# Start of self-attention: one rotation from GpSimd to VectorE, and two VectorE jobs in another order

### What does this kernel compute?

```python
x = x + xattn(layernorm(x), ctx_512, ...)
# self-attention
h = layernorm(x)
q = (h @ wq).reshape(B, T, 16, 32)
lat = h @ w_down                        # 256 wide
k = (lat @ wk_up).reshape(B, T, 16, 32)
v = (lat @ wv_up).reshape(B, T, 16, 32)
q, k = rope(q, cos, sin), rope(k, cos, sin)
#   rope: x1, x2 = even, odd elements of a head
#   out = stack([x1 * c - x2 * s, x1 * s + x2 * c])
scores = einsum('bqhd,bkhd->bhqk', q, k) / sqrt(32)
# pages of 128 keys, T = 32: every key is allowed
x = x + einsum('bhqk,bkhd->bqhd', softmax(scores), v).reshape(B, T, 512) @ wo
x = x + moe(layernorm(x), Wr, W1, W2, W3)   # top 2 of 8 experts
```

### Which lines change?

VectorE computes the rotated queries of tile 0 into `qr`, through the same scratch tiles `part_cos` and `part_sin`; GpSimd's list leaves that rotation out and begins with the keys of tile 0. The semaphore `gA` is raised four times for it as before, now by VectorE. In VectorE's list the statistics of tile 3 stand ahead of the first `turn_heads`, and Wo's low part behind it.

```diff
@@ VectorE (dve)
+                def rotate_first():
+                    aQ.wait(dve, 0, "done")
+                    heads, pair = "p (h d) -> p h d", "p (h f e) -> p h f e"
+                    dve.tensor_tensor(part_cos[:].rearrange(heads, h=NH), qraw[:].rearrange(heads, h=NH),
+                                      rope_t[:, 0, :].unsqueeze(1).to_broadcast([P, NH, HD]), ALU.mult).then_inc(gA.sem, 1)
+                    for e in range(2):
+                        dve.tensor_tensor(part_sin[:].rearrange(pair, h=NH, e=2)[:, :, :, e],
+                                          qraw[:].rearrange(pair, h=NH, e=2)[:, :, :, 1 - e],
+                                          rope_t[:, 1, :].rearrange("p (f e) -> p f e", e=2)[:, :, e].unsqueeze(1)
+                                          .to_broadcast([P, NH, HD // 2]), ALU.mult).then_inc(gA.sem, 1)
+                    gA.wait(dve, 0, "q3")
+                    dve.tensor_tensor(qr[:], part_cos[:], part_sin[:], ALU.add).then_inc(gA.sem, 1)
+
                 low(0)
                 latents(0)
                 statistics(vN, gN, 2, st6, mv)
                 w.low(dve, 2)
+                rotate_first()
                 low(1)
                 latents(1)
-                w.low(dve, 3)
+                statistics(vN, gN, 3, st6, mv)
                 dve.wait_ge(c_set, 8)
                 turn_heads(0)
+                w.low(dve, 3)
                 low(2)
-                statistics(vN, gN, 3, st6, mv)
@@ GpSimd (pool)
                 power(vN, gN, aN, 2, mv, rstd, shift)
-                rotate(0, aQ, qraw, qr, "q")
+                gA.next = gA.names.index("k1")
                 rotate(0, aK, kraw, kr, "k")
                 power(vN, gN, aN, 3, mv, rstd, shift)
                 rotate(1, aQ, qraw, qr, "q")
```

### Where does the old version spend its time?

The page is one execution under the profiler, slowest core; times in us unless marked ns, Lnnn a source line. Parts: engine busy times, 40 slices in busy tenths (PEclk is TensorE's granted clock), DMA queues, the critical chain, the costliest instruction groups (busy, mean ns, idle before and its releaser), DMA issues. The chain is left out here.

```text
span 1498.8 us, 39481 instructions
## 1 busy us (share of the span) xinstructions
PE 1436.7 (96%) x14944; PEld 1284.1 (86%) x14944; DVE 1087.7 (73%) x1941; ACT 807.3 (54%) x1525; POOL 544.1 (36%) x814
## 2 busy tenths in 40 slices
PE   7999999999999999998899998799999999999998
PEld 6888888888888888876788787688999999999997
DVE  3677777777677776775567686797887878787885
ACT  4666666666666666654333434345555555555452
POOL 1222222222222222234866877453332333334232
PEclk9999999999999999999999999799999999999999
DMA  6301101100001100100001104179877878787871
GB/s 238 126 26 30 30 22 28 28 23 27 28 22 28 28 28 22 30 9 1 31 31 38 38 31 156 59 216 317 270 262 256 274 252 268 261 279 244 289 255 46
DMA packets 130733, 174.10 MB, mean 116 GB/s; under 512 B 16953, under 2 KB 89337, under 8 KB 130626
## 3 DMA queue, kind: packets, MB, share of 16 engines
q1 hardware_dynamic: 120242, 145.56, 30.1%
q0 software_dynamic: 10384, 27.05, 5.0%
HBM read 157.18 MB, written 19.06 MB: 118 GB/s over the span
## 5 line engine op out<-in xcount | busy, mean ns | idle before, releaser
L2215 DVE TENSOR_TENSOR split<-raw,split 128x1024 fp32r<-128x1024 f32 x204 | 242.3, 1220 | 6.6 <-ACT split L2155 4.0
L52 PE MATMUL bank<-split_xT,split 128*128 128x256 f32 x768 | 217.1, 283 | 0.4
L54 PE MATMUL bank<-split_xT,split 128*128 128x256 f32 x768 | 216.2, 282 | 0.0
L53 PE MATMUL bank<-split_xT,split 128*128 128x256 f32 x768 | 216.1, 281 | 0.0
L2155 ACT CAST split<-raw 128x1024 fp32r<-128x1024 f32 x202 | 203.2, 1048 | 5.9 <-DMA raw<-in_L_ffn_W_dram 4.0
L596 ACT ACTIVATE Pr<-xa_s,nmax 128x257 f32<-128x257 f32 x256 | 118.7, 473 | 125.1 <-DVE nmax L696 125.1
L2175 ACT ACTIVATE sl<-bank 128x256 f32<-128x256 f32 x115 | 44.2, 384 | 241.8 <-PE bank L54 232.8
L52 PE MATMUL xa_s<-split,split 128*128 128x258 f32 x512 | 150.6, 294 | 1.9 <-DVE split L628 1.9
L52 PEld LDWEIGHTS bank<-split_xT,split 128*128 128x128 f32 x768 | 145.5, 189 | 6.6 <-issue 2.5
L53 PEld LDWEIGHTS bank<-split_xT,split 128*128 128x128 f32 x768 | 145.6, 190 | 3.2
L53 PE MATMUL xa_s<-split,split 128*128 128x258 f32 x512 | 145.8, 285 | 0.0
(11 more groups left out here) (314 smaller groups left out, 3918.5 us busy)
## 6 DMA issues: line engine op xcount, KB each, us to landing
raw<-in_L_ffn_W_dram SPq DMA_DIRECT2D x207, 512.0 KB
raw<-in_ctx_dram SPq DMA_DIRECT2D x64, 256.0 KB, 2.6
out_dram<-x_res SPq DMA_DIRECT2D x16, 256.0 KB
xs<-xn SPq DMA_DIRECT2D x16, 256.0 KB
x_res<-in_x_dram SPq DMA_DIRECT2D x1, 3584.0 KB, 19.0
VL<-v_last_rows SPq DMA_DIRECT2D x128, 2.0 KB, 1.5
raw_o<-in_L_xattn_Wo_dram SPq DMA_DIRECT2D x1, 1024.0 KB, 6.5
raw_q<-in_L_xattn_Wq_dram SPq DMA_DIRECT2D x1, 1024.0 KB, 9.6
```

What stands on the lines that cost most here:

```text
L52: pe.matmul(out, lh, rh, start=start, stop=False)
L53: pe.matmul(out, ll, rh, start=False, stop=False)
L54: return pe.matmul(out, lh, rl, start=False, stop=stop)
L2215: vW.done(dve.tensor_tensor(lo, raw, hi.bitcast(F32), ALU.subtract), f"p{c}{q}")
```

### How long did it take before?

| | before |
|---|---|
| median of 3 runs | 1499.35 us (1497.35 to 1503.95) |
| profiled execution, its time | 1500.6 us |
| profiled execution, its span | 1498.8 us |
| granted TensorE clock, mean | 0.988 |
| TensorE (PE) busy | 1436.7 us (96%) |
| VectorE (DVE) busy | 1087.7 us (73%) |
| ScalarE (ACT) busy | 807.3 us (54%) |
| GpSimd (POOL) busy | 544.1 us (36%) |

### Did it help?

Run time stayed within half a per cent, down by 0.34%.

| | before | after |
|---|---|---|
| median | 1501.55 us (20 runs) | 1496.44 us (20 runs) |
| lowest to highest | 1497.35 to 1507.99 us | 1492.48 to 1502.35 us |
| profiled execution, its time | 1500.6 us | 1494.64 us |
| profiled execution, its span | 1498.8 us | 1492.9 us |
| granted TensorE clock, mean | 0.988 | 0.990 |

The ratio is 0.9966, 95% interval 0.9955 to 0.9976. Of 1501.55 us that is 5.1 us less, between 3.6 and 6.8. The change is faster, by less than half a per cent.

What follows compares the result with a forecast made beforehand. GpSimd was taken to set the pace at self-attention's start, TensorE nearly everything behind. Gains of 2.0 and 0.5 + 1.0 + 1.0 us, less 0.2, made 4.3: 1499.35 to 1495.0 us, 8 in 10 between 1491.0 and 1498.8.

Steps and rivals of the forecast that it cites:

- GpSimd bounds the start: Start of self-attention: GpSimd hardly rests from the first rotation on, and TensorE waits behind it, about 6 us by 731 us.
- VectorE has room for the rotation: Tile 0's queries: VectorE, idle 3.50 us there, rotates them in about 2.7 us; the keys' rotation starts 2 us sooner.
- The low part of tile 1 comes up to 0.5 us later, cost 0.2 us: VectorE's list: low(1) comes up to 0.5 us later behind the added rotation, taking 0.2 us off the gain.
- Wo's subtraction stretches GpSimd's part_sin (the two sine products) by 2 us, and only moves: Moving the 2.29 us subtraction frees tile 0's keys of 2 us but puts them on tile 1's queries.
- GpSimd lead by about 4.5 us: After Kt is ready near 701.9 us, GpSimd leads by about 4.5 us, which lets TensorE gain at later waits.
- TensorE collects 2.0 us first and 2.5 later: TensorE's 2.0 us wait for tile 0's turned keys goes, then 0.5 + 1.0 + 1.0 us more from later waits.
- three later waits: TensorE's waits after the one for the turned keys were to give 0.5, 1.0 and 1.0 us.
- Kept to the end: The 4.3 us gain lasts to the kernel's end, since TensorE bounds nearly everything behind.
- The clock of the stage's end: Strongest way to slower: shifted work meets 5 us more of low clock, giving 1502 us; slower by over 0.5% had 0.04.

### Why was the prediction right?

The forecast was 1495.0 us, 4.3 us under the 1499.35 known then. The medians of 20 runs each are 1501.55 before and 1496.44 after, 5.1 us apart (3.6 to 6.8). The time came out 1.4 us over the forecast: the base of 3 runs lay 2.2 us under that of 20, and the gain was 0.8 us larger than forecast. The cause is that GpSimd gets through its list 4.73 us sooner when it reaches the queries of tile 1, and TensorE, which waited for its results, is sooner by the same amount.

**GpSimd bounds the start: held, and it is the main cause.** The claim was that GpSimd hardly rests at the start of self-attention and TensorE waits behind it. In the kernel before, GpSimd has one rest of note ahead of tile 1's queries, 2.41 us for tile 3's statistics. TensorE waits 2.01 us for the turned keys of tile 0, 0.87 for the low part of tile 2's latents, 1.28 ahead of the first projection and 1.34 for the normalized input of the experts' choice, all late through GpSimd. With the change GpSimd starts tile 1's queries 4.73 us sooner, and TensorE is 4.72 us sooner where it weights tile 1's values by their probabilities (times counted in each trace from the first matmul of the latents). With one rotation put back on GpSimd behind the keys of tile 0, one whose result nothing uses, the first scores stayed early and yet only 0.22 us of the 4.72 were left; that kernel took 1501.19 us beside 1502.50 for the one before.

**VectorE has room for the rotation: held, with a term too large.** It was forecast at 2.7 us, with the queries ready at 696.5 us and the keys' rotation starting 2 us sooner. It took 2.10 us, and the keys started 2.44 us sooner (2.83 on the clock, less 0.39 by which that execution came early). The 128x512 passes took 0.69 us, as forecast, and both halves together 0.76. The broadcast table cost nothing: the product with it and the sum without it both took 0.69 us. The Trainium skill, "VectorE: DVE Perf Modes", section "The TRN2 errata — SBUF-src ops pay a fixed extra latency per instruction", gives (N+151)/0.96 ns for a float32 tensor_tensor add, 691 ns for N = 512. The trace agrees with 0.69 us. GpSimd's product and sum of the same size took 1.29 and 1.27 us, so the rotation is worth about 4.6 us there and 2.1 on VectorE.

**The low part of tile 1 comes up to 0.5 us later, cost 0.2 us: missed.** It came at the same time (696.40 us before; 696.01 + 0.39 after), since it waits for ScalarE's high part, which ended 0.52 us behind VectorE's rotation. The term of 0.2 us is zero.

**Wo's subtraction stretches GpSimd's part_sin (the two sine products) by 2 us, and only moves: held.** The part_sin fell from 3.75 to 1.78 us. The stall met the shift of tile 3's layer norm, 2.37 us for 0.27, and not the rotation of tile 1's queries as forecast; since the shift stands right ahead of it in GpSimd's list, the queries were held up all the same. Putting the subtraction back ahead of the turns, with the rotation and the early statistics kept, changed little: 1497.45 us, 4.5 us faster than before (2.6 to 6.5), against 5.1 (3.6 to 6.8). The times do not tell the two apart. In the traces the old place costs 0.50 us at the first scores and 0.09 us at tile 1's weighted values.

**The early statistics: not weighed.** The prediction had GpSimd lead by about 4.5 us. The steps that it priced give only 2 us of this, the earlier start of the keys; Wo's stall merely moved, and the statistics had no term. So the 4.5 us were near the measured 4.73, but their working does not carry them. In the traces the 4.73 us are 2.44 from the earlier start of the keys and 2.41 from the wait for tile 3's statistics, which is gone, while the stall of Wo's subtraction, 1.97 us taken off the part_sin and 2.10 put on the shift, nearly cancels. The place of the statistics was a condition of the gain. With the rotation on VectorE but the old order, GpSimd idled 5.22 us for tile 3's statistics, and the kernel took 1500.01 us, 2.1 us faster by the ratio (0.2 to 4.2). With the new order and the rotation left on GpSimd it took 1499.07 us, 1.8 us faster (-0.3 to 3.8). The intervals of the halves just touch that of the whole, so the times alone would not settle it; in the traces GpSimd's leads, 1.56 and 2.23 us, add up to 3.8 where both together give 4.73. The rotation frees GpSimd, and the early statistics let it go on.

**TensorE collects 2.0 us first and 2.5 later: held, a little small.** It collected 2.08 us at the first scores, 3.56 at the first residual and 4.72 at tile 1's weighted values, so 2.64 later. Of the three later waits, forecast to give 0.5, 1.0 and 1.0 us, that for the low part of tile 2's latents gave 0.29, that ahead of the first projection went altogether (1.28), and that for the normalized input of the experts' choice gave 1.16. Of the first 0.58 us stays: TensorE's own latents end, then ScalarE casts (0.37 us) and VectorE subtracts (0.42), while TensorE has 0.6 us of transposes to do.

**Kept to the end: held.** 4.47 us are there at the stage's last residual, and 5.1 in the medians. Single traces vary here: with the rotation alone the lead grew from 1.57 us at tile 1 to 3.93 at the last residual, which stays unexplained. The clock of the stage's end, feared for the slower side, was 0.84 from 900 to 975 us before and 0.86 after, so it took nothing back in these two traces.

### What carries over to other kernels?

Work moved off the slow engine of a pipeline's start brings only what that engine can then use: look at what its next instruction waits for, here the statistics of a later tile in VectorE's list, and move that forward too. The two moves were worth 2.1 us (0.2 to 4.2) and 1.8 us (-0.3 to 3.8) alone and 5.1 us (3.6 to 6.8) together. A long wait of TensorE that is removed proves nothing by itself; put the work back on the suspected engine behind that point and see whether the wait comes back somewhere else.

### What did the runs show of the hardware?

VectorE and GpSimd held each other up, in both directions, where VectorE's operation had two inputs in SBUF. GpSimd's shift, a 128x1 operation of 0.26 us, took 2.37 us in two kernels beside VectorE's 2.26 us subtraction of Wo, and part_sin 3.70 to 3.75 us instead of 1.78. The other way round, with the extra rotation on GpSimd, the same subtraction took 2.85 us:

```profile
699.91 2.85 DVE L838 TENSOR_TENSOR sa_wo_lo<-raw,sa_wo_hi 128x2048 fp32r<-128x2048 f32 x1
```

```profile
699.32 1.29 POOL L1568 TENSOR_TENSOR part_cos<-kr,rope_t 128x512 f32<-128x512 f32 x1
700.68 3.70 POOL L1572 TENSOR_TENSOR part_sin<-kr,rope_t 128x256 f32<-128x256 f32 x2
```

It began while part_cos was running (until 700.61) and took about 0.6 us longer, which is most of that overlap; the part_sin behind it then waited for the subtraction. VectorE's probabilities (Pm from Ex, 128x512) took 1.17 us in the kernel before, 1.43 with the new order alone and 0.69 in the changed kernel. With one input in PSUM nothing grew: in the changed kernel VectorE's low part of tile 1 (sa_xT_lo) took its 0.69 us from 696.01 while GpSimd's part_cos ran from 695.64 in its 1.27 us. The Trainium skill, "SBUF — State Buffer", section "Who interferes with whom", states that a VectorE instruction with two SBUF inputs contends with a GpSimd instruction that reads SBUF. The Trainium skill, "SBUF — State Buffer", section "Summary: rules for kernel authors", adds that the one that issues second blocks fully until the first has finished. The traces agree within 0.15 us where the order is clear. In the kernel before, the second half of part_sin grew by 1.96 us when 2.10 of the subtraction were left, and Pm by 0.48 when 0.61 of a part_sin were left; with the extra rotation the subtraction grew by 0.59 when 0.70 of part_cos were left. The shift of 2.37 us is less clear: its record begins 0.06 to 0.07 us before that of the subtraction, and yet it is the shift that grew.
